# Expert weights transposed on the chip, or laid out by the host: a cross-attention and mixture-of-experts kernel

## The chip, the core and the metric

The kernel runs on one core of a Trainium2 chip. A core has five engines that run their own instruction streams and meet at semaphores: TensorE (PE in the profile, its weight loads as PEld), VectorE (DVE), ScalarE (ACT), GpSimd (POOL) and SyncE (SP), which here only issues DMAs. TensorE reads on-chip memory (SBUF) and writes PSUM, eight banks of 128 x 512 fp32. The metric is the device time of the kernel in microseconds, lower is better.

## The reference

For a batch of 4 sequences of 512 tokens of width 128:

```python
x = x + xattn(layernorm(x), ctx, ctx, mask, gamma, beta)   # 77 context rows, softmax, layernorm of the result
h = layernorm(x)
out = silu(h @ Wg_s.T) * (h @ Wu_s.T) @ Wd_s.T             # shared expert, inner width 256
probs = sigmoid(h @ Wr.T + rb)                              # 8 experts
scores, idx = top_k(probs, 2)
for e in range(8):
    out += cw[..., e] * (silu(h @ Wg[e].T) * (h @ Wu[e].T) @ Wd[e].T)   # cw: a token's two scores, else 0
x = x + out
```

Wg and Wu have the shape 8 x 256 x 128, Wd 8 x 128 x 256, all fp32. A matmul contracts over the partition axis. The up weights Wg[e] and Wu[e] are therefore needed with the width 128 on the partitions, and the down weights with the inner width on them; as they stand in memory they are the other way round.

## The kernel before, in words

There are 2048 tokens, in 4 batches of 512, and the kernel has three stages.

**Attention and routing, to about 43 us.** For each batch b the kernel normalises x, transposes it on TensorE (`turn("x", b)`, which issues four PE transposes against the identity `ident`, L990), makes the attention logits, the softmax and the values, the new x and its layernorm `h` (`h_rows`, L696), and transposes `h` (`turn("h", b)`). `router(b)` makes the router's logits in PSUM. On DVE `best`, `best_experts`, `picks` and `slots` (L710 to L752) work out for the first two batches (h = 0) in which row of a DRAM table each token lands; `places(0)` on PE (L1072, L1074) counts for them. POOL does the small roots (`x_root`, `values_root`, `x1_root`), adds beta (`add_beta`, L392) and writes the low parts of h (`remainder`, L419).

**Shared expert, about 41 to 66 us.** It has eight half steps n (two for each batch): `shared_up(n, k)` on PE, a Silu on ACT, a product on DVE, and after every second one `shared_down` (L1123). In the same stretch POOL issues 32 indirect DMAs that scatter the tokens to the table (`scatter`, L434): 16 for group 0 (the first two batches), 8 for group 1 and 8 for group 2. SP loads the first eight tiles of 128 tokens (`load`, L321) when all 16 scatters of group 0 have landed.

**Experts, about 68 to 145 us.** There are 39 steps of one tile of 128 sorted tokens: `turn_tokens` (L1202), `up` (three fp32r matmuls, L1094 to L1096), `turn_product` (L1216) and `down` (L1224) on PE, with the work of ACT and DVE between; POOL sends each result row to DRAM (`send`, L491). The last batch's `shared_down(B - 1)` stands in the order of PE after the second `turn_tokens`. At the end the two results of each token are loaded and added.

Each up weight is used as a sum of two fp32r parts, `w_hi` (a rounded copy, made on ACT) and `w_lo` (the rest, made on DVE). In the kernel before, SP loads the weights as they stand (`wg_raw`, `wu_raw`, `wd_raw`, L304 to L311). `turn_weights(at)` transposes one expert's up weights, or two experts' down weights, by four PE transposes into a PSUM bank; `take_weights(at)` on ACT copies the bank to `w_hi` (L534) or `w_down` (L536, L539), and for an up weight `split_weights(at)` on DVE subtracts `w_hi` from the bank into `w_lo` (L760). The 14 entries of `WEIGHTS` are placed by hand. The shared expert's up weights are turned at about 19 us, its down weights with the router's weights at 27 us, the down weights of experts 0 to 5 and the up weights of expert 0 at 30 us, and the remaining eight entries in the shared stage, one after most half steps. The router's weights `wr_raw` are turned along with the shared down weights into `wrT`.

`keep_warm(n, to)` issues n matmuls of ones whose result nobody uses (L1130), at places where PE would wait. The order on every engine is the order of the code; no planner moves anything. The four small loads gamma, beta, rb and wr count on one semaphore, `small_in`, on which POOL waits before `add_beta(0)` and DVE before `c_both` is made.

Of the kernel before, what the change touches and what calls it, by code (L numbers as in the profile page):

```python
# [48 lines left out]
G = 3  # L49
# [6 lines left out]
def bass_xattn_moe(nc, x, ctx_in, mask, gamma, beta, wg_s, wu_s, wd_s, wg, wu, wd, wr, rb, out):  # L56
# [3 lines left out]
    with ExitStack() as stack:  # L60
# [29 lines left out]
        wr_raw = sb("wr_raw", [E, D])  # L90
        wrT = sb("wrT", [P, E])

        wg_raw = sb("wg_raw", [P, E + 1, IC, D])
        wu_raw = sb("wu_raw", [P, E + 1, IC, D])
        wd_raw = sb("wd_raw", [P, E + 1, I])
# [91 lines left out]
        got = wg_raw[:].rearrange("p e c d -> p (e c d)")[:, 0:B * J * D].rearrange("p (b n) -> p b n", b=B)  # L187
        got2 = wu_raw[:].rearrange("p e c d -> p (e c d)")[:, 0:B * J * D].rearrange("p (b n) -> p b n", b=B)
# [24 lines left out]
        def bW(at):  # L213

            return bL[0] if at < AHEAD or at == len(WEIGHTS) - 1 else bO[min(at - AHEAD, 3)]

        def ps_cnt(g):
# [5 lines left out]
        we_in = [sem(f"we_in{n}") for n in range(E // 2)]  # L223
        c_in, small_in, ws_in = sem("c_in"), sem("small_in"), sem("ws_in")
# [5 lines left out]
        w_turned, w_taken = sem("w_turned"), sem("w_taken")  # L230
# [37 lines left out]
        WEIGHTS = ([("up", E), ("down", E), ("down", 0), ("down", 2), ("down", 4), ("up", 0), ("down", 6)]  # L268
                   + [("up", e) for e in range(1, E)])
        AHEAD = 2  # L270
        BESIDE = len(WEIGHTS) - B * IC

# [3 lines left out]
        def split(at):  # L276

            return sum(kind == "up" for kind, _ in WEIGHTS[:at])
# [9 lines left out]
        def _(sp):  # L288
# [12 lines left out]
            sp.dma_start(wr_raw[:], wr).then_inc(small_in, 16)  # L301
            for b in range(2, B):
                sp.dma_start(masks[:, b], msk[b]).then_inc(mask_in[b], 16)
            sp.dma_start(wg_raw[:, E], wg_s.rearrange("(c p) d -> p c d", p=P)).then_inc(ws_in, 16)  # L304
            sp.dma_start(wu_raw[:, E], wu_s.rearrange("(c p) d -> p c d", p=P)).then_inc(ws_in, 16)
            sp.dma_start(wd_raw[:, E], wd_s).then_inc(ws_in, 16)
            for n in range(E // 2):
                e = 2 * n
                sp.dma_start(wg_raw[:, e:e + 2], wg[e:e + 2].rearrange("e (c p) d -> p e c d", p=P)).then_inc(we_in[n], 16)
                sp.dma_start(wu_raw[:, e:e + 2], wu[e:e + 2].rearrange("e (c p) d -> p e c d", p=P)).then_inc(we_in[n], 16)  # L310
                sp.dma_start(wd_raw[:, e:e + 2], wd[e:e + 2].rearrange("e p i -> p e i")).then_inc(we_in[n], 16)  # L311
# [202 lines left out]
        def _(act):  # L514
# [15 lines left out]
            def take_weights(at):  # L530
                kind, n = WEIGHTS[at]
                act.wait_ge(w_turned, at + 1)
                if kind == "up":
                    ins = act.copy(w_hi[:, n * 2 * I:(n + 1) * 2 * I], bW(at)[:])  # L534
                elif n == E:
                    act.copy(w_down[:, n * I:(n + 1) * I], bW(at)[:, 0:I])  # L536
                    ins = act.copy(wrT[:], bW(at)[:, I:I + E])
                else:
                    ins = act.copy(w_down[:, n * I:(n + 2) * I], bW(at)[:])  # L539
                ins.then_inc(w_taken, 1)  # L540
# [41 lines left out]
            take_weights(1)  # L582
# [3 lines left out]
            take_weights(2)  # L586
            leading(1)
            take_weights(3)
            take("h", 2)
            leading(2)  # L590
            take_weights(4)
            take("h", 3)
            leading(3)
            take_weights(5)
# [7 lines left out]
            for n in range(B * IC):  # L602
                act.wait_ge(u_ps, 2 * n + 1)
                if n >= 2:
                    act.wait_ge(a_d, n - 1)
                act.activation(sgT[n % 2][:], bU(2 * n)[:], ACT.Silu).then_inc(sg_d, 1)
                if n < B * IC - 1:
                    take_weights(BESIDE + n)
                if n == B * IC - 2:
                    take_weights(BESIDE + n + 1)  # L610
                if n % IC == 0 and n > IC:
                    take_y(n // IC - 2)
# [41 lines left out]
        def _(dve):  # L654
# [99 lines left out]
            def split_weights(at):  # L754

                kind, n = WEIGHTS[at]
                if kind == "up":
                    dve.wait_ge(w_taken, at + 1)
                    cols = slice(n * 2 * I, (n + 1) * 2 * I)
                    dve.tensor_tensor(w_lo[:, cols], bW(at)[:], w_hi[:, cols].bitcast(F32), ALU.subtract).then_inc(w_split, 1)  # L760
# [58 lines left out]
            split_weights(5)  # L819
# [68 lines left out]
            for n in range(B * IC):  # L888
# [12 lines left out]
                if n < B * IC - 1:  # L901
                    split_weights(BESIDE + n)
                if n == B * IC - 2:
                    split_weights(BESIDE + n + 1)
# [79 lines left out]
        def _(pe):  # L984
# [27 lines left out]
            def turn_weights(at):  # L1012
                kind, n = WEIGHTS[at]
                pe.wait_ge(ws_in if n == E else we_in[n // 2], 48)
                if at == 0:
                    pe.wait_ge(sc_d, J * (B - 1))
                elif at == len(WEIGHTS) - 1:
                    pe.wait_ge(picks_d, G)
                elif AHEAD <= at < AHEAD + 4:
                    pe.wait_ge(x1_d, J * (B - 1 + (at - AHEAD) // 2))  # L1020
                else:
                    pe.wait_ge(w_taken, at)
                    pe.wait_ge(w_split, split(at))
                if kind == "up":
                    pieces = [w[:, n, c, :] for w in (wg_raw, wu_raw) for c in range(IC)]
                elif n == E:
                    pe.wait_ge(small_in, 64)
                    pieces = [wd_raw[:, n, c * P:(c + 1) * P] for c in range(IC)] + [wr_raw[:]]
                else:
                    pieces = [wd_raw[:, e, c * P:(c + 1) * P] for e in (n, n + 1) for c in range(IC)]  # L1030
                turn_pieces(bW(at), pieces).then_inc(w_turned, 1)

# [19 lines left out]
            def router(b):  # L1052
                h = b // 2
                pe.wait_ge(taken, nth("h", b) + 1)
                if b == 0:
                    pe.wait_ge(w_taken, AHEAD)
                    pe.wait_ge(w_split, split(AHEAD))
                    pe.wait_ge(sc_d, J * B)
# [39 lines left out]
            def shared_up(n, k):  # L1098

                b, c = n // IC, n % IC  # L1100
                if n == 0 and k == 0:
                    pe.wait_ge(x1_d, J * B)
                    pe.wait_ge(w_split, split(1))
                    pe.wait_ge(w_taken, AHEAD + 3)
# [10 lines left out]
            def shared_down(b):  # L1115
                pe.wait_ge(a_d, IC * (b + 1))
                if b == 0:
                    pe.wait_ge(taken, len(THROUGH))
                if b >= 2:
                    pe.wait_ge(y_taken, b - 1)  # L1120
# [30 lines left out]
            turn_weights(0)  # L1151
# [6 lines left out]
            turn_weights(1)  # L1158
# [18 lines left out]
            for n in range(B * IC):  # L1177
# [4 lines left out]
                if n % IC == 0 or n < IC:  # L1182
                    turn_weights(BESIDE + n)
                if n == B * IC - 2:
                    turn_weights(BESIDE + n + 1)
# [7 lines left out]
                if n % IC == 1 and n > IC:  # L1193
                    shared_down(n // IC - 1)
                    if n < B * IC - 1:
                        turn_weights(BESIDE + n)
# [38 lines left out]
            pe.wait_ge(w_taken, len(WEIGHTS))  # L1235
# [59 lines left out]
```

## Time and profile before

| | |
|---|---|
| median of 3 runs | 162.06 us |
| the runs | 160.5, 162.06 and 165.93 us |
| the profiled execution, its span | 160.4 us |
| busy: PE, PEld | 124.9 us (78%), 106.3 us (66%) |
| busy: DVE, POOL, ACT | 110.1 us (69%), 100.6 us (63%), 71.9 us (45%) |
| instructions | 3439 |
| DMA queue of SP | 19369 packets, 13.40 MB |

The profiled execution has no time of its own beside its span; the fastest timed run is 0.1 us longer than that span. A matmul that is busy is not a matmul at its peak, since ends are modelled, and the shares are means over three stages with different limits. The chain of waits, and the engines' instructions in order of time, tell more than the shares.

### The profile page before, as it was taken

The numbers are of one execution on the slowest core, as the hardware profiler recorded it, in microseconds if no ns is written. First come the engines' busy times: TensorE is split into PE (matmuls) and PEld (weight loads), VectorE is DVE, ScalarE is ACT, GpSimd is POOL, SyncE is SP. The second block draws the span as 40 slices with busy tenths as digits, with TensorE's granted clock in tenths as the row PEclk, the third lists the DMA queues.
The fourth block names the chain that finished last, engine by engine and source line by source line (L and its number), as shares of the span: only waits on it lengthen the run. The fifth ranks groups of instructions, "written<-read, shape, count | busy, mean of one in ns | idle before, by whom it ended". The sixth has DMA issues, their size and how long they took to land.

```text
span 160.4 us, 3439 instructions
## 1 busy us (share of the span) xinstructions
PE 124.9 (78%) x769; PEld 106.3 (66%) x770; DVE 110.1 (69%) x453; ACT 71.9 (45%) x229; POOL 100.6 (63%) x135
## 2 busy tenths in 40 slices
PE   7879878995999899589948993999399859992000
PEld 6679766994788687477837882888288748871000
DVE  1989789999857998455895772467367724767363
ACT  3358786566234234316634561455256623651000
POOL 7569897797277777777777777247436724577000
PEclk9999999999579999978999999599999996999555
DMA  4899921325111111262535243212313300011993
GB/s 130 228 333 308 304 73 42 90 65 163 43 51 51 51 63 58 80 158 57 147 104 178 74 112 113 61 50 87 96 33 83 88 35 16 35 49 51 320 336 143
DMA packets 21655, 18.28 MB, mean 114 GB/s; under 512 B 2576, under 2 KB 18457, under 8 KB 21641
## 3 DMA queue, kind: packets, MB, share of 16 engines
q1 hardware_dynamic: 19369, 13.40, 30.1%
q0 software_dynamic: 2272, 4.72, 8.0%
q8 instruction: 5, 0.08, 0.2%
q14 instruction: 9, 0.07, 0.1%
HBM read 10.22 MB, written 6.85 MB: 106 GB/s over the span
## 4 chain that ended last, share of the span: by engine, by line
PE 38%; POOL 16%; DVE 14%; issue 12%; DMA 12%; SPq 4%; ACT 1%; ACTq 0%; DVEq 0%; POOLq 0%
PE bank_X L1224 9%; PE bank_O L1094 7%; PE bank_O L1095 6%; PE bank_O L1096 6%; POOL table L434 6%; PE bank_O L1216 5%; DMA wu_raw<-results 4%; DMA wr_raw<-in_L_ffn_Wr 3%; POOL xb L392 2%; DVE rows L696 2%; PE bank_L L1202 2%; DMA table<-rows,slot 2%; POOL results L491 2%; DVE base L683 2%; POOL r L408 2%
## 5 line engine op out<-in xcount | busy, mean ns | idle before, releaser
L491 POOL DMA_INDIRECT results<-hT,side x39 | 37.8, 970 | 27.4 <-ACT hT L628 15.1
L434 POOL DMA_INDIRECT table<-rows,slot x32 | 31.0, 969 | 12.6 <-issue 9.1
L1094 PE MATMUL bank_O<-w_hi,hTt_hi 128*128 x39 | 20.4, 524 | 10.0 <-issue 7.6
L938 DVE COPY xs<-bank_O 128x256 f32<-128x256 f32 x39 | 16.5, 424 | 16.5 <-PE bank_O L1216 14.0
L624 ACT ACTIVATE sgT<-bank_O 128x256 f32<-128x256 f32 x39 | 15.0, 384 | 27.2 <-PE bank_O L1096 27.0
L1224 PE MATMUL bank_X<-w_down,xs 128*128 x156 | 24.9, 284 | 0.1
L1224 PEld LDWEIGHTS bank_X<-w_down,xs 128*128 128x128 f32 x156 | 21.3, 198 | 0.3 <-issue 0.3
L628 ACT ACTIVATE hT<-bank_X,side 128x128 f32<-128x128 f32 x39 | 14.3, 368 | 12.6 <-PE bank_X L1224 12.4
L932 DVE TENSOR_TENSOR xs<-sgT,bank_O 128x256 f32<-128x256 f32 x39 | 16.0, 410 | 1.8 <-ACT sgT L624 1.8
L1095 PE MATMUL bank_O<-w_lo,hTt_hi 128*128 x39 | 16.1, 414 | 0.0
L1096 PE MATMUL bank_O<-w_hi,hTt_lo 128*128 x39 | 16.1, 412 | 0.0
L1216 PE MATMUL bank_O<-ident,xs 128*128 128x128 f32 x78 | 15.5, 281 | 0.4 <-ACT hT L628 0.4
L922 DVE COPY side<-xt 128x4 f32<-128x4 f32 x39 | 7.2, 184 | 12.4 <-ACT hTt_hi L618 12.0
L1094 PEld LDWEIGHTS bank_O<-w_hi,hTt_hi 128*128 128x128 f32 x39 | 8.2, 210 | 11.1 <-issue 11.1
L1216 PEld LDWEIGHTS bank_O<-ident,xs 128*128 128x128 f32 x78 | 11.0, 144 | 6.5 <-DVE xs L932 1.3
L1202 PE MATMUL bank_L<-ident,xt 128*128 128x128 f32 x39 | 11.5, 295 | 2.3 <-DMA xt<-table 2.3
L618 ACT CAST hTt_hi<-bank_L 128x128 fp32r<-128x128 f32 x39 | 10.1, 260 | 3.8 <-PE bank_L L1202 3.6
L925 DVE TENSOR_TENSOR hTt_lo<-bank_L,hTt_hi 128x128 fp32r<-128x128 f32 x39 | 11.1, 286 | 0.0
L1096 PEld LDWEIGHTS bank_O<-w_hi,hTt_lo 128*128 128x128 f32 x39 | 7.9, 202 | 2.0
L534 ACT CAST w_hi<-bank_O 128x512 fp32r<-128x512 f32 x7 | 4.1, 586 | 11.0 <-PE bank_O L990 11.0
L1047 PE MATMUL bank_O<-c_both,pT 77*128 77x256 f32 x32 | 7.9, 390 | 1.3 <-ACT pT L525 0.7
L1094 PE MATMUL bank_O<-hT_hi,w_hi 128*128 128x512 f32 x16 | 8.1, 504 | 0.8 <-DVE xs L767 0.8
(166 smaller groups left out, 277.8 us busy)
## 6 DMA issues: line engine op xcount, KB each, us to landing
xt<-table SPq DMA_DIRECT2D x39, 66.0 KB, 2.0
xs<-in_x SPq DMA_DIRECT2D x4, 256.0 KB, 4.0
wg_raw<-in_L_ffn_Wg SPq DMA_DIRECT2D x4, 256.0 KB, 4.5
wu_raw<-in_L_ffn_Wu SPq DMA_DIRECT2D x4, 256.0 KB, 4.8
wd_raw<-in_L_ffn_Wd SPq DMA_DIRECT2D x4, 256.0 KB, 5.8
rows<-rows SPq DMA_DIRECT2D x4, 256.0 KB, 2.7
wg_raw<-results SPq DMA_DIRECT2D x4, 256.0 KB, 4.1
wu_raw<-results SPq DMA_DIRECT2D x4, 256.0 KB, 5.2
```

Of the source, the lines that this page charges most:

```text
L434: pool.indirect_dma_start(out=table, out_offset=bass.IndirectOffsetOnAxis(ap=slot[:, h, k, j:j + 1], axis=0), in_=rows[:, 2 * h + j // J, ...
L491: pool.indirect_dma_start(out=results, out_offset=bass.IndirectOffsetOnAxis(ap=side[u][:, DEST - D:DEST - D + 1].bitcast(I32), axis=0), in ...
L624: act.activation(sg[u % 2], bG[u % 2][:, 0:I], ACT.Silu).then_inc(esg_d, 1)
L628: act.activation(yt[u], bY[u % 2][:, 0:D], ACT.Copy, scale=side[u][:, SCORE - D:SCORE - D + 1]).then_inc(ey_sb, 1)
L932: dve.tensor_tensor(act_a[u % 2], sg[u % 2], bG[u % 2][:, I:2 * I], ALU.mult).then_inc(ea_d, 1)
L938: dve.tensor_copy(aT[u % 2], bS[u % 2][:, 0:I]).then_inc(eaT_d, 1)
L1094: pe.matmul(to, l_hi, r_hi, start=True, stop=False)
L1095: pe.matmul(to, l_hi, r_lo, start=False, stop=False)
L1096: return pe.matmul(to, l_lo, r_hi, start=False, stop=True)
L1202: pe.transpose(bH[u % 2][:, 0:P], xt[u][:, 0:D], ident[:]).then_inc(xh_ps, 1)
L1216: ins = pe.transpose(bS[u % 2][:, c * P:(c + 1) * P], act_a[u % 2][:, c * P:(c + 1) * P], ident[:])
L1224: ins = pe.matmul(bY[u % 2][:, 0:D], aT[u % 2][:, c * P:(c + 1) * P], w_down[:, bass.ds(e * I + c * D, D)], start=(c == 0), stop=(c == IC ...
```

## The change

The host joins Wg and Wu (with the shared expert as the ninth) to one array `w_up` with the contraction, 128, on the first axis, lays out the down weights as `w_dn` with the inner width on the first axis, and transposes the router's weights. The kernel loads `w_up` to `w_raw`, `w_dn` straight to `w_down`, and the router's weights straight to `wrT`. `turn_weights`, its PSUM banks and its waits go, with the copies of the down and router weights on ACT. `take_weights` and `split_weights` remain for the nine up weights, and now read `w_raw` in SBUF in place of a PSUM bank. The nine are placed anew: the shared expert's at the same place as before on both engines, expert 0's on ACT ahead of `take("h", 3)` and on DVE behind `slots(0)`, and the others one after each of the first seven half steps. SP issues 6 weight DMAs in place of 15. The ending reads `got` and `got2` into `w_raw`, of the same size.

```diff
-            sp.dma_start(wr_raw[:], wr).then_inc(small_in, 16)
+            sp.dma_start(wrT[:], wr).then_inc(small_in, 16)
...
-            sp.dma_start(wg_raw[:, E], wg_s.rearrange("(c p) d -> p c d", p=P)).then_inc(ws_in, 16)
-            sp.dma_start(wu_raw[:, E], wu_s.rearrange("(c p) d -> p c d", p=P)).then_inc(ws_in, 16)
-            sp.dma_start(wd_raw[:, E], wd_s).then_inc(ws_in, 16)
+            sp.dma_start(w_raw[:, columns(E)], w_up[:, columns(E)]).then_inc(ws_in, 16)
+            sp.dma_start(w_down[:], w_dn).then_inc(wd_in, 16)
             for n in range(E // 2):
...
+                two = slice(2 * n * 2 * I, (2 * n + 2) * 2 * I)
+                sp.dma_start(w_raw[:, two], w_up[:, two]).then_inc(we_in[n], 16)
...
             def take_weights(at):
-                kind, n = WEIGHTS[at]
-                act.wait_ge(w_turned, at + 1)
-                if kind == "up":
-                    ins = act.copy(w_hi[:, n * 2 * I:(n + 1) * 2 * I], bW(at)[:])
...
+                n = WEIGHTS[at]
+                act.wait_ge(ws_in if n == E else we_in[n // 2], 16)
+                act.copy(w_hi[:, columns(n)], w_raw[:, columns(n)]).then_inc(w_taken, 1)
...
             def split_weights(at):
...
-                    dve.tensor_tensor(w_lo[:, cols], bW(at)[:], w_hi[:, cols].bitcast(F32), ALU.subtract).then_inc(w_split, 1)
+                n = WEIGHTS[at]
+                dve.wait_ge(w_taken, at + 1)
+                dve.tensor_tensor(w_lo[:, columns(n)], w_raw[:, columns(n)], w_hi[:, columns(n)].bitcast(F32),
+                                  ALU.subtract).then_inc(w_split, 1)
...
             turn("p", 2)
-            turn_weights(0)
             pe.wait_ge(sc_d, J * B)
             keep_warm(WAITS[0], bL[1])
...
             turn("h", 0)
-            turn_weights(1)
             turn("h", 1)
             router(0)
             router(1)
-            turn_weights(2)
-            turn_weights(3)
-            turn_weights(4)
-            turn_weights(5)
             keep_warm(WAITS[1], bL[1])
             turn("h", 2)
...
-                if n % IC == 0 or n < IC:
-                    turn_weights(BESIDE + n)
-                if n == B * IC - 2:
-                    turn_weights(BESIDE + n + 1)
```

## Rows read from the trace of the kernel before

**Rows 1.** The chain of waits in order of time: start us, us, what.
```profile
62.32 3.74 DMA table<-rows,slot
...
66.78 2.07 DMA xt<-table
...
69.22 2.46 PE bank_X L1123 x16
71.69 0.43 PE bank_O L1094
...
73.88 0.23 PE bank_O L1096
...
90.26 0.45 PE bank_X L1224 x4
91.73 0.45 PE bank_X L1224 x4
```

**Rows 2.** POOL in order of time, the first and sixteenth scatter, [idle before it <-releaser].
```profile
43.04 1.24 POOL L434 DMA_INDIRECT table<-rows,slot  x1 [3.14 <-DVE slot L752]
...
62.32 0.95 POOL L434 DMA_INDIRECT table<-rows,slot  x1 [0.30 <-issue]
```

**Rows 3.** PE in order of time, from 30 to 70 us.
```profile
30.56 1.51 PE L990 MATMUL bank_O<-ident,wd_raw 128*128 128x128 f32 x12
...
36.66 0.63 PE L990 MATMUL bank_X<-ident,rows 128*128 128x128 f32 x4 [0.56 <-DVE rows L696]
...
40.30 0.69 PE L1072 MATMUL bank_L<-gone,before 128*128 128x64 f32 x2 [1.28 <-DVE gone L730]
...
47.03 0.38 PE L990 MATMUL bank_O<-ident,wg_raw 128*128 128x128 f32 x2
...
47.46 0.29 PE L1089 MATMUL bank_L<-gone,ones 128*128 128x8 f32 x2
...
64.31 1.95 PE L1123 MATMUL bank_X<-w_down,xs 128*128 128x128 f32 x16
68.05 0.33 PE L1202 MATMUL bank_L<-ident,xt 128*128 128x128 f32 x1 [1.79 <-DMA xt<-table]
```

**Rows 4.** POOL and DVE in order of time, around the wait for the small loads.
```profile
10.80 1.41 POOL L392 TENSOR_TENSOR xb<-xs,beta_b 128x512 f32<-128x512 f32 x1 [1.40 <-DMA wr_raw<-in_L_ffn_Wr]
...
12.57 1.54 POOL L388 TENSOR_TENSOR r<-v,minus_half 128x4 f32<-128x4 f32 x1
...
17.02 1.02 POOL L388 TENSOR_TENSOR r<-v,minus_half 128x4 f32<-128x4 f32 x1
...
12.56 0.68 DVE L798 TENSOR_TENSOR c_both<-c_both,gamma_b 77x512 f32<-77x512 f32 x1
```

**Rows 5.** DMA queues: packets, MB, share of 16 engines' span.
```profile
q1 hardware_dynamic: 19369, 13.40, 30.1%
```

**Rows 6.** DVE and POOL in order of time, around the first weight split.
```profile
25.98 0.68 DVE L760 TENSOR_TENSOR w_lo<-bank_L,w_hi 128x512 fp32r<-128x512 f32 x1
...
27.82 1.13 DVE L683 SCALAR_TENSOR_TENSOR base<-bank_O,r,xb 128x128 f32<-128x128 f32 x4
...
26.41 0.20 POOL L406 TENSOR_TENSOR v<-sq,eps 128x4 f32<-128x4 f32 x1
```

**Rows 7.** DVE and POOL in order of time, behind the last expert step.
```profile
144.71 2.51 DVE L771 TENSOR_TENSOR base<-base,xT 128x512 f32<-128x512 f32 x4
...
144.69 0.96 POOL L491 DMA_INDIRECT results<-hT,side  x1 [0.41 <-issue]
146.00 1.45 POOL L491 DMA_INDIRECT results<-hT,side  x1 [0.35 <-issue]
```

**Rows 8.** By stretch: busy us of PE, PEld, DVE, ACT, POOL, granted clock, DMA.
```profile
35.00:40.00 5.00, 3.46 (x24) 2.81 (x23) 4.95 (x34) 3.23 (x7) 4.08 (x6) 0.94 0.48 141
...
70.00:75.00 5.00, 5.00 (x23) 3.99 (x21) 2.79 (x15) 1.39 (x5) 3.78 (x5) 0.66 0.36 98
```

More of the change, by code:

```diff
@@ L53, with bass_xattn_moe @@
 PLAN = 16
-def bass_xattn_moe(nc, x, ctx_in, mask, gamma, beta, wg_s, wu_s, wd_s, wg, wu, wd, wr, rb, out):
+def bass_xattn_moe(nc, x, ctx_in, mask, gamma, beta, w_up, w_dn, wr, rb, out):
     table = nc.dram_tensor("table", [TABLE, ROW], F32).ap()
@@ L266, in bass_xattn_moe, with columns @@
                    ("p", 2), ("p", 3), ("h", 0), ("h", 1), ("h", 2), ("h", 3)]
[L268 to L271, printed above, removed]
+        WEIGHTS = [E] + list(range(E))
         def nth(kind, n):
             return THROUGH.index((kind, n))
-        def split(at):
-            return sum(kind == "up" for kind, _ in WEIGHTS[:at])
+        def columns(e):
+            return slice(e * 2 * I, (e + 1) * 2 * I)
         def stage(i, n):
@@ L818, in _ @@
             slots(0)
-            split_weights(5)
+            split_weights(1)
             def plan_picks(g):
@@ L1273, in _, with laid_out @@
                 down(*stage(0, s - 3)[:2], e[s - 3 - lead])
-_INS = ['x', 'ctx_1024', 'mask_BxSxS2_ik1', 'L0_xattn_gamma', 'L0_xattn_beta', 'L0_ffn_Wg_s', 'L0_ffn_Wu_s', 'L0_ffn_Wd_s',
-        'L0_ffn_Wg', 'L0_ffn_Wu', 'L0_ffn_Wd', 'L0_ffn_Wr', 'L0_ffn_rb']
+def laid_out(inputs):
+    import numpy as np
+    both = [np.concatenate([inputs["L0_ffn_Wg"], inputs["L0_ffn_Wu"]], axis=1),
+            np.concatenate([inputs["L0_ffn_Wg_s"], inputs["L0_ffn_Wu_s"]], axis=0)[None]]
+    up = np.concatenate(both, axis=0)
+    down = np.concatenate([inputs["L0_ffn_Wd"], inputs["L0_ffn_Wd_s"][None]], axis=0)
+    return {
+        "x": inputs["x"], "ctx": inputs["ctx_1024"], "mask": inputs["mask_BxSxS2_ik1"],
+        "gamma": inputs["L0_xattn_gamma"], "beta": inputs["L0_xattn_beta"],
+        "w_up": up.transpose(2, 0, 1).reshape(D, (E + 1) * 2 * I),
+        "w_dn": down.reshape(E + 1, D, IC, P).transpose(3, 0, 2, 1).reshape(P, (E + 1) * I),
+        "wr": inputs["L0_ffn_Wr"].T, "rb": inputs["L0_ffn_rb"],
+    }
 def kernel(**inputs):
@@ L1286 @@
     arrays, args = {}, []
-    for name in _INS:
-        a = np.ascontiguousarray(inputs[name])
+    for name, value in laid_out({k: np.asarray(v) for k, v in inputs.items()}).items():
+        a = np.ascontiguousarray(value)
         arrays[f"in_{name}"] = a
```

76 lines of the change are left out of this document (13 added, 63 removed).

## The prediction

> **What bounds the kernel now.** I read the chain of waits first, in order of time, then each engine in order of time at the joints that the chain shows. In the chain the reader is to see a handover at 62 to 69 us [rows 1]: the last of the 16 scatters of group 0 lands 3.74 us after its start, a load of the first token tile takes 2.07 us, and only then PE goes on. POOL's own list [rows 2] shows why it is that late: the first scatter starts at 43.04 us, once `slots(0)` on DVE is done, and the sixteenth at 62.32, 15 steps of 1.29 us, with only 0.30 us of issue ahead of each. The start of the expert stage is thus slots(0) plus 16 scatters plus a landing and a load. PE has its shared stage beside that. Its list [rows 3] shows the last shared matmuls ready at 64.31 + 1.95 = 66.26 us and then 1.79 us of idle time that a token load ends. From there the experts run at PE's pace, a step each 1.47 us (91.73 - 90.26 [rows 1]), so whatever delays their start delays the end by as much.
>
> **What the change takes away, and why I cost it at nothing.** One turn of up weights takes PE 0.43 us (47.03 to 47.46 [rows 3]). In the shared stage seven of these go and one turn of down weights, which cost PE some 0.7 us at the lower clock (an estimate: 0.43 us and a half more): 7 x 0.43 + 0.7 = 3.7 us. PE would then be done near 62.5 instead of 66.3 us, and would wait for the same token tile, whose time POOL sets. The cover is POOL's chain; were it gone, 3.7 us would be the prize. Before 43 us PE loses another 2.8 us of turns (1.51 us for 12 of them at 30.56 [rows 3], two up turns of 0.43 and the first down turn with the router's weights, some 0.4). None of it was waited for by what leads to slots(0): ahead of `turn("h", 3)` and `places(0)` PE idles 0.56 and 1.28 us until DVE has its rows and counts [rows 3]. The ACT copies that go stood beside the same DVE work. The six larger weight DMAs are issued by SP ahead of anything that it must wait for, and the weights are used after 20 us: nothing. The new waits are for those loads alone (ACT's copies for the up weights, the first `shared_down` for the down weights, `router(0)` for the small loads, which are in before 10.8 us [rows 4]); what is queued behind them is the shared stage, so they cost nothing unless a load is late by over ten microseconds. Expert 0's copy on ACT now stands ahead of `take("h", 3)`; its cover is the wait for turn("h", 3), which starts only at 36.66 us [rows 3], and without that cover it would cost the copy itself.
>
> **What it adds, term by term.**
> 1. The router's weights now go in as 128 rows of 32 bytes, not 8 rows of 512. They are the last of the four small loads for which POOL idles 1.40 us before adding beta [rows 4], and POOL's list is then full up to 22 us. The mean packet of SP's queue took 0.301 x 160.4 us x 16 / 19369 = 40 ns [rows 5]; 128 packets are 8 for each of 16 engines, so 0.32 us above, and below nothing, as the bytes are the same and the load still stands behind the same x tile. I take 0.15 us, the middle, since short packets should lie under the mean.
> 2. `split_weights(0)` subtracts two SBUF operands in place of a PSUM bank and one in SBUF. Where DVE ran such a form, `c_both` at 12.56 us, a small root on POOL that started 0.01 us later took 1.54 us, against 1.02 us for the same root at 17.02 [rows 4]: it waited for the rest of the DVE instruction. The first split ends near 26.6 us, POOL's next small step starts at 26.41, on the way to the root for which DVE waits at 27.82 [rows 6]. So 0.15 to 0.2 us if only the remainder is waited for, 0.52 above, nothing below: 0.15 us.
> 3. PE goes into the end of the attention with less work, so the granted clock may fall from 2.4 to 1.2 GHz earlier than before. It now falls just ahead of 40 us, after a stretch with 3.46 us of PE work in five [rows 8]; with the turns gone the stretch before it looks like that too. From turn("h", 3) at 36.66 to the end of the router PE needs 2.36 us (40.30 - 1.28 - 36.66 [rows 3]); doubled, that is 1.08 us past its slack of 1.28. Nothing below, since DVE leads there: I take 0.2 us, near the end that the slack favours.
> 4. Eight splits (expert 0's behind slots(0), seven in the half steps) now run with two SBUF operands beside the 16 scatters. The nearest row is behind the last step, where four such DVE instructions of 0.63 us each run beside POOL's sends [rows 7]: the send that starts in the midst of them takes 1.45 us, the one that started just ahead of the first 0.96. A scatter that starts inside a split would so wait for the rest of it. Scatters start every 1.26 us (0.96 + 0.30), so a split of 0.6 us catches one in 0.6 / 1.26 = 48 of 100 cases, for 0.3 us in the mean: 8 x 0.48 x 0.3 = 1.15 us. Ends: nothing, and 8 x 0.49 = 3.9 us. I take 1.15, by the row.
> The Trainium skill ("SBUF — State Buffer", section "Who interferes with whom") says that a DVE instruction with two SBUF inputs contends with a GpSimd instruction that reads SBUF, but that tensor_tensor was not seen to stall a DMA issued from there. By that sentence this term would be zero and the sum 1.3; the 1.45 us row speaks against it.
> 5. The clock at the start of the expert stage. PE's idle time before its first token tile grows from 1.79 to some 5.5 us. Before, 1.79 us of idle already brought 1.2 GHz in the next five us (0.66 granted [rows 8]): the matmul of 0.23 us takes 0.43, and the last `shared_down`, which stands behind the second token tile, 2.46 us against 1.95 [rows 1, 3]. If it starts at 1.2 GHz it takes 3.9, 1.4 us more, and three more up matmuls at 0.20 us each make 2.0. If the low stretch lies wholly in the idle time, 0.5 us of `shared_down` and four up matmuls (0.8) come back: -1.3. I take +0.8, nearer to the upper end, because the idle time that was seen to bring the low clock is the shorter one.
>
> The sum is 0.15 + 0.15 + 0.2 + 1.15 + 0.8 = 2.45 us on the profiled execution's 160.4: 162.85. That execution stands at the fastest of the three runs, the median is 1.66 us above it, and the changed kernel will be judged by a median too. I add a third of that distance: **163.4 us**.
>
> **The rivals.**
> - *The splits stop the scatters outright* (slower). Place: POOL, 43 to 62 us. Splits and scatters could fall into step, since both wait on the same half steps. With six of eight hits at 0.49 us term 4 is 2.9, the sum 4.2 and the time 165.2; with all eight 166.1. It decides from four hits on: 2.0 + 1.3 = 3.3 us, over 2% of 160.4. For it: the 1.45 us row. Against it: DVE already runs short instructions on two SBUF operands there, and the sixteenth scatter still starts within 0.1 us of where an undisturbed row of them would put it (43.04 + 1.24 + 0.30 + 14 x 1.26 = 62.22, and 62.32 was read [rows 2]). 24%.
> - *No contention and no clock loss* (no change). A send's start beside a subtract was seen once only, and the long low stretch may fall into the idle time. Terms 1 to 3 leave 0.5 us: 160.9, or 161.4 with the same third. This is the case to which the skill's sentence belongs. 14%.
> - *PE sets the end after all* (faster). If scatters wait for something that PE releases, or the token load does, the 3.7 us of the shared stage come off: 156.7. Against it: the 0.30 us between scatters is issue, and PE waits for a DMA at 68.05 [rows 2, 3]. 8%.
> - *The forecast*, as summed. 54%.
>
> **How the numbers follow.** The forecast alone reaches from 161.2 to 165 us, its terms moved within their ends. With the second rival below it and most of the first above it, the range is 160.4 to 166.2, which leaves out the third rival (8%), the far end of the first and a few disturbed cases. What a measurement of this kernel can tell from no change is about 2%, 3.2 us. Faster: the third rival, 8%. Slower: the first rival, 24%, and the upper tenth of the forecast, 5%: 29%. Within: 63%.
>
> **What would show it.** In the changed kernel's trace: POOL's first scatter still near 43 us, later by 0.3 to 0.7; the interval between first and sixteenth longer than 19.28 us, with single scatters of 1.2 to 1.5 us, each beside a DVE split; PE idle from about 62 us until the first token tile; the last shared_down near 3.9 us with the granted clock at 0.5. Steps of 1.47 us after that, as before. It would be wrong if all scatters stay at 0.96 us (term 4), if POOL's wait before adding beta shrinks (term 1), or if the first token tile arrives earlier than 68 us, which nothing above allows.

## The result, and the profile after

The changed kernel takes **165.13 us** (median of 4 runs, 164.47 to 166.8), the kernel before 161.28 us (4 runs, 160.28 to 165.93). The ratio is **1.025**, 95% interval 1.0153 to 1.0347: slower by 1.5 to 3.5%. Some executions of either kernel are disturbed, slower at a lower granted clock; the ratios leave those out, the medians do not.

The changed profile has a span of 162.7 us against 160.4, and busy times of PE 122.8 us (before 124.9), DVE 108.0 (110.1), ACT 69.9 (71.9) and POOL 100.6 (100.6). Each engine has as much to do as before or less, and the end is 2.3 us later. What grew is time at the low clock: the mean granted clock is 0.870 after and 0.910 before.

In the page after, the row of TensorE's granted clock (40 slices of 4.07 us, tenths of full speed) and SP's queue read:

```profile
PEclk9999999855599999559996999689999996999555
q1 hardware_dynamic: 14361, 13.40, 26.6%
```

Slices nine to eleven, about 33 to 45 us, hold the 5s that matter. The queue moves the same 13.40 MB in 14361 packets instead of 19369 [rows 5], and the time does not fall with it.

**The end of the attention** is where the first loss stands. PE after, in order of time (start us, us, engine, line, what, idle time before it and its releaser):

```profile
30.42 1.14 PE L1079 MATMUL bank_L<-ones 128*128 128x128 f32 x8
33.09 1.09 PE L961 MATMUL bank_X<-ident,rows 128*128 128x128 f32 x4 [1.54 <-DVE rows L670]
33.97 1.92 PE L1079 MATMUL bank_L<-ones 128*128 128x128 f32 x8
...
36.43 1.88 PE L1011 MATMUL bank_L<-wrT,hT 128*128 128x8 f32 x8
38.16 1.09 PE L961 MATMUL bank_X<-ident,rows 128*128 128x128 f32 x4
...
40.33 1.71 PE L1011 MATMUL bank_L<-wrT,hT 128*128 128x8 f32 x8
41.89 0.67 PE L1021 MATMUL bank_L<-gone,before 128*128 128x64 f32 x2
42.35 0.63 PE L1023 MATMUL bank_L<-gone,ones 128*128 128x64 f32 x2
```

The four transposes of `turn("h", 2)` and `turn("h", 3)` take 1.09 us each time; before, the same four took 0.63 [rows 3]. The clock fell to 1.2 GHz at 31.6 us, where it had fallen at 39.4 before, and rose only at 45.3. Where the row of weight turns stood before (1.51 us at 30.56 [rows 3]) there are now the ones and then 1.54 us of idle time. `turn("h", 3)` starts at 38.16 instead of 36.66, with no idle time ahead of it where 0.56 us had been [rows 3].

DVE and POOL after, in order of time, around slots(0) and the scatters:

```profile
38.43 0.36 DVE L701 TENSOR_TENSOR pick<-pick_e,expert 128x64 f32<-128x64 f32 x2
...
43.02 0.23 DVE L720 TENSOR_TENSOR at<-bank_L,region 128x64 f32<-128x64 f32 x1 [3.00 <-PE bank_L L1023]
```

```profile
44.27 1.40 POOL L421 DMA_INDIRECT table<-rows,slot  x1 [2.40 <-DVE slot L726]
...
51.03 1.06 POOL L421 DMA_INDIRECT table<-rows,slot  x1 [0.30 <-issue]
...
63.95 0.95 POOL L421 DMA_INDIRECT table<-rows,slot  x1 [0.30 <-issue]
```

DVE is done with its own counting by 40.03 us and waits 3.00 us for PE's `places(0)`. Before, it was PE that waited there, 1.28 us for DVE [rows 3]. The first scatter starts at 44.27 instead of 43.04 [rows 2], and the sixteenth 19.68 us behind it, where it had been 19.28.

**The start of the experts** is the second place. PE after:

```profile
61.11 1.95 PE L1072 MATMUL bank_X<-w_down,xs 128*128 128x128 f32 x16
68.28 0.48 PE L1139 MATMUL bank_L<-ident,xt 128*128 128x128 f32 x1 [5.22 <-DMA xt<-table]
69.26 0.47 PE L1139 MATMUL bank_L<-ident,xt 128*128 128x128 f32 x1 [0.51 <-DMA xt<-table]
69.53 3.41 PE L1072 MATMUL bank_X<-w_down,xs 128*128 128x128 f32 x16
72.69 0.48 PE L1043 MATMUL bank_O<-w_hi,hTt_hi 128*128 x1
```

And PE before:

```profile
68.90 0.33 PE L1202 MATMUL bank_L<-ident,xt 128*128 128x128 f32 x1 [0.52 <-DMA xt<-table]
69.06 2.63 PE L1123 MATMUL bank_X<-w_down,xs 128*128 128x128 f32 x16
71.34 0.77 PE L1094 MATMUL bank_O<-w_hi,hTt_hi 128*128 x1
```

PE ends its shared work 3.2 us earlier than before (63.06 against 66.26 [rows 3]) and gives all of it to a wait: 5.22 us instead of 1.79, 3.43 more. Most of the turns' time in the shared stage, 3.7 us by the prediction's estimate, is there. The granted clock now falls inside this wait, at 65.8 us, and stays at 1.2 GHz to 72.6; before, it fell at 70.2 and rose at 73.6. The last shared_down so takes 3.41 us instead of 2.63 (2.46 in the chain of waits [rows 1], which counts it from the end of the tile), and the first up matmul starts 1.35 us later than before.

The account of these two executions: first scatter +1.23; from it to the sixteenth +0.40; from there to the first token tile -1.40 (5.73 to 4.33 us); from the first tile to the second +0.13; from the second to the first up matmul +0.99 (2.44 to 3.43 us); from there to the end +0.95 (89.06 to 90.01 us). The sum is +2.30.

### The profile page after: what moved, and what is told of

It is laid out like the page before. It is cut to its first block, busy times and chain, and to the rows that moved or that the text cites. A ratio compares the mean times of both kernels' runs of the same rounds, so it can differ in the third digit from the quotient of the medians.

```text
span 162.7 us, 3296 instructions
## 1 busy us (share of the span) xinstructions
PE 122.8 (75%) x714; PEld 104.9 (64%) x715; DVE 108.0 (66%) x453; ACT 69.9 (43%) x223; POOL 100.6 (62%) x135
## 3 DMA queue, kind: packets, MB, share of 16 engines
q1 hardware_dynamic: 14361, 13.40, 26.6%
## 4 chain that ended last, share of the span: by engine, by line
PE 38%; POOL 16%; DVE 14%; issue 13%; DMA 11%; SPq 4%; ACT 1%; DVEq 0%; POOLq 0%; ACTq 0%
PE bank_X L1161 9%; POOL table L421 6%; PE bank_O L1043 6%; PE bank_O L1045 5%; PE bank_O L1044 5%; PE bank_O L1153 5%; DMA wrT<-in_wr 4%; DMA w_raw<-results 3%; POOL results L478 3%; POOL xb L379 2%; PE bank_L L1139 2%; PE bank_L L1011 2%; DVE base L657 2%; PE bank_X L1072 2%; POOL r L395 2%
## 5 line engine op out<-in xcount | busy, mean ns | idle before, releaser
L421 POOL DMA_INDIRECT table<-rows,slot x32 | 31.4, 981 | 11.9 <-issue 9.1
L1043 PE MATMUL bank_O<-w_hi,hTt_hi 128*128 x39 | 19.6, 503 | 10.2 <-issue 7.7
L1161 PE MATMUL bank_X<-w_down,xs 128*128 x156 | 25.9, 293 | 0.1
L1161 PEld LDWEIGHTS bank_X<-w_down,xs 128*128 128x128 f32 x156 | 22.6, 209 | 0.3 <-issue 0.3
L1153 PE MATMUL bank_O<-ident,xs 128*128 128x128 f32 x78 | 16.1, 290 | 0.6 <-ACT hT L602 0.4
L1045 PE MATMUL bank_O<-w_hi,hTt_lo 128*128 x39 | 16.1, 413 | 0.0
L1139 PEld LDWEIGHTS bank_L<-ident,xt 128*128 128x128 f32 x39 | 6.0, 153 | 6.4 <-DMA xt<-table 6.2
L1072 PE MATMUL bank_X<-w_down,xs 128*128 128x128 f32 x64 | 9.3, 309 | 0.0
L1072 PEld LDWEIGHTS bank_X<-w_down,xs 128*128 128x128 f32 x64 | 9.2, 225 | 0.2
```

The lines of the kernel that those rows point to most:

```text
L421: pool.indirect_dma_start(out=table, out_offset=bass.IndirectOffsetOnAxis(ap=slot[:, h, k, j:j + 1], axis=0), in_=rows[:, 2 * h + j // J, ...
L1043: pe.matmul(to, l_hi, r_hi, start=True, stop=False)
L1045: return pe.matmul(to, l_lo, r_hi, start=False, stop=True)
L1072: ins = pe.matmul(bY[b % 2][:, j * D:(j + 1) * D], prodT[(b % 2) * IC + c][:, j * P:(j + 1) * P], w_down[:, E * I + c * D:E * I + (c + 1) ...
L1139: pe.transpose(bH[u % 2][:, 0:P], xt[u][:, 0:D], ident[:]).then_inc(xh_ps, 1)
L1153: ins = pe.transpose(bS[u % 2][:, c * P:(c + 1) * P], act_a[u % 2][:, c * P:(c + 1) * P], ident[:])
```

## The experiments

Ratios are against the kernel before, run on the same chip. The edits ran in three groups, each on a chip of its own: the larger amounts of ones with the late splits; the smaller amounts; and the last three kernels, the only group with the changed kernel beside it. Across groups the ratios are to be compared, not the times. `keep_warm(n)` issues n matmuls of ones, as in the kernel.

### More ones in the attention's tail

If the low clock there is the loss, work that nobody needs, put where the turns were, gets it back.

```diff
-            keep_warm(WAITS[0], bL[1])
+            keep_warm(WAITS[0] + 4, bL[1])
...
             turn("h", 0)
+            keep_warm(3, bL[1])
             turn("h", 1)
...
-            keep_warm(WAITS[1], bL[1])
+            keep_warm(WAITS[1] + 16, bL[1])
             turn("h", 2)
```

> The changed kernel with 23 matmuls of ones at the places before 43 us where 23 weight transposes went (4 after the wait for the attention scores, 3 after turn(h, 0), 16 after router(1)). Theory A (PE's clock in the tail of the attention): the granted clock stays at 2.4 GHz until after turn(h, 3) as in the kernel before, places(0) is ready 1.2 us earlier, POOL's first scatter starts near 43.0 us and not 44.27, and the time falls by about 1.2 us against the changed kernel's 165.1, to some 164 us. Rival B (the splits that read two SBUF operands hold up POOL): the first scatter stays at 44.3 us, since it is held by the split behind slots(0), and the time stays near 165 us.

Measured: 163.51 us, ratio 1.010 (1.0007 to 1.0194). The amount was mis-sized: each matmul of ones stands as two records, so the row of 20 is 40, and part of it ran at 1.2 GHz (31.5 to 34.9 us). PE of this kernel:

```profile
30.33 6.34 PE L1079 MATMUL bank_L<-ones 128*128 128x128 f32 x40
36.50 0.60 PE L961 MATMUL bank_X<-ident,rows 128*128 128x128 f32 x4
```

They delay `turn("h", 2)` to 36.50 us (33.09 in the changed kernel). Even so the first scatter came at 43.56 instead of 44.27, since what followed ran at 2.4 GHz until 41.7 us. Half the amount:

```diff
-            keep_warm(WAITS[0] + 4, bL[1])
+            keep_warm(WAITS[0] + 2, bL[1])
-            keep_warm(3, bL[1])
+            keep_warm(2, bL[1])
-            keep_warm(WAITS[1] + 16, bL[1])
+            keep_warm(WAITS[1] + 8, bL[1])
```

> As the first experiment, with half the matmuls of ones in the tail (2, 2 and 8 more): each of them runs as two passes of 0.11 us, so that run had put 6.2 us of them ahead of turn(h, 2) and kept the attention waiting. Theory A: clock 2.4 GHz up to turn(h, 3), nothing waits for the ones, first scatter at 43.0 us, about 1.2 us less than the changed kernel: near 163.5 us. If the first scatter is at 43.0 us and the time does not follow, the later stages have taken the gain back.

Measured: 162.99 us, **ratio 1.0045** (0.9998 to 1.0093). PE of this kernel:

```profile
31.67 2.92 PE L1079 MATMUL bank_L<-ones 128*128 128x128 f32 x24
34.44 0.60 PE L961 MATMUL bank_X<-ident,rows 128*128 128x128 f32 x4
...
37.57 0.63 PE L961 MATMUL bank_X<-ident,rows 128*128 128x128 f32 x4 [0.29 <-DVE rows L670]
...
41.20 0.49 PE L1021 MATMUL bank_L<-gone,before 128*128 128x64 f32 x2 [1.27 <-DVE gone L704]
```

This execution took 163.81 us, longer than the median, and its first scatter starts at 43.96 us, not at 43.0, since the rows of the last batch themselves are 0.9 us later than before. The picture of before is back all the same: PE waits for DVE ahead of `turn("h", 3)` and of `places(0)` (0.29 and 1.27 us), and slots(0) ends 6.2 us behind the rows of the last batch, as before (36.52 to 42.74), against 7.6 in the changed profile (36.38 to 43.97; here 37.42 to 43.65). By the two ratios, 1.025 and 1.0045, twelve matmuls of ones take back most of the loss with nothing else touched; but the changed kernel was not run beside this one, and in the last group, where it was, the same ones with late splits take back about half.

### The splits behind the scatters

```diff
-                if 2 + n < len(WEIGHTS):
-                    split_weights(2 + n)
...
+            for late in range(2, len(WEIGHTS)):
+                split_weights(late)
```

> The changed kernel with the splits of experts 1 to 7 moved on DVE behind the last product of the shared stage, into DVE's idle time ahead of the first token tile, so that only one of eight runs beside the 16 scatters. Theory B by the forecast's term 4: the interval from first to sixteenth scatter falls by 1.15 us. By the changed kernel's trace, where it is 19.68 us against 19.28 before, it can fall by 0.4 us only, and the time by 0.4 us, which the timing hardly tells from nothing. No scatter is then longer than 0.96 us but the first.

Measured: 164.41 us, ratio 1.0167 (1.0075 to 1.0259). POOL of this kernel:

```profile
44.67 1.40 POOL L421 DMA_INDIRECT table<-rows,slot  x1 [2.39 <-DVE slot L726]
...
51.43 0.96 POOL L421 DMA_INDIRECT table<-rows,slot  x1 [0.30 <-issue]
...
64.07 0.96 POOL L421 DMA_INDIRECT table<-rows,slot  x1 [0.30 <-issue]
```

Every scatter behind the first takes 0.95 or 0.96 us and the interval is 19.40 instead of 19.68, so in the changed profile the seven splits cost the scatters at most 0.28 us. The first, beside expert 0's split which stays where it was, still takes 1.40 us against 1.24 [rows 2]. The tail stayed at 1.2 GHz from 30.3 to 47.4 us, and the first scatter came at 44.67. The interval of the ratio is too wide to tell this kernel's time from the changed one's; the scatters' own rows have to settle the size.

They show a cost that depends on where in a split a scatter starts. In the kernel with 18 ones ahead of the first tile (below) the splits stand where the changed kernel has them, and the interval is 19.41 all the same. Nor do late splits always keep clear of the scatters. They follow one another without a gap, here from 61.58 to 66.05 us, and the three scatters that start within that row (62.80, 64.07 and 65.33 us) take 0.96 us each. In the kernel with all three edits in the smaller amounts (below) the row stands from 57.98 to 62.39, and POOL has in it

```profile
58.14 1.36 POOL L421 DMA_INDIRECT table<-rows,slot  x1 [0.30 <-issue]
```

In each of the two kernels below that add ones at the loop's entry or right behind the shared stage, two scatters in the row take 1.26 to 1.50 us.

### Ones ahead of the first token tile

```diff
             e = experts(0, PEEL - 1)
+            keep_warm(40, bL[1])
             for s in range(PEEL):
```

> The changed kernel with 40 matmuls of ones (4.4 us at 2.4 GHz) in PE's idle time ahead of the first token tile. Theory A (the clock at the start of the experts): the last shared_down takes 1.95 us in place of 3.2, the first up product comes about 1.2 us earlier, and the time falls by 1.0 to 1.7 us. Rival C: the first steps are held by DVE and its planning, so that PE's gain of 1.2 us is waited away by step 8 (85.4 us in the changed kernel), and the time stays within 0.4 us. The first scatter stays at 44.3 us under both.

Measured: 165.24 us, ratio 1.0217 (1.0125 to 1.031). Forty take 9.17 us (`x80` in the trace) and the first tile is turned at 72.74 us, 4.5 us late; yet the first up matmul is only 2.0 us later than in the changed kernel (74.66 against 72.69), since shared_down takes 1.95. With 18 in place of 40:

> As the second experiment, with 18 matmuls of ones (36 passes, 4.0 us) ahead of the first token tile, so that they end before it comes at 68.3 us. Theory A: the last shared_down runs at 2.4 GHz in 1.95 us, the first up product is 1.2 us earlier, and the time falls by about 1.2 us to some 164 us. Rival C: DVE's planning waits it away by step 8 and the time stays near 165 us.

Measured: 165.52 us, ratio 1.0098 (1.003 to 1.0166). PE of this kernel:

```profile
65.22 4.26 PE L1079 MATMUL bank_L<-ones 128*128 128x128 f32 x36 [1.11 <-issue]
69.32 0.50 PE L1139 MATMUL bank_L<-ident,xt 128*128 128x128 f32 x2
69.65 1.96 PE L1072 MATMUL bank_X<-w_down,xs 128*128 128x128 f32 x16
71.36 0.48 PE L1043 MATMUL bank_O<-w_hi,hTt_hi 128*128 x1
```

The tail is as bad as in the changed kernel (first scatter at 44.35), the first tile is 1.0 us later, and still the first up matmul is 1.33 us earlier and the span 160.9 instead of 162.7. So the clock at the start of the experts is a loss of its own in the changed kernel, beside the tail's.

### The edits together

Tail, late splits and ones ahead of the first tile in one kernel, the diffs as above, first with the larger amounts of ones (4, 3 and 16 in the tail, 40 ahead of the tile), then with the smaller (2, 2 and 8, and 18):

> All three edits together: warm matmuls in the tail of the attention and ahead of the first token tile, and late splits. If each loss is separate: 1.2 + 1.2 + 0.4 = 2.8 us less than the changed kernel, some 162.3 us, a ratio to the kernel before of about 1.005. If it stays above 1.015, something else of the change costs time, and I would look behind step 8, where the changed kernel's clock falls once more.

> Ones in the tail and ahead of the first token tile in the smaller numbers, and the splits of experts 1 to 7 behind the last product. If the three losses are separate, 1.2 + 1.2 + 0.3 us less than the changed kernel: about 162.4 us, level with the kernel before. If it stays at 1.015 or above, a loss of the change is left that these three do not touch.

Measured: 168.67 us, ratio 1.0419 (1.0325 to 1.0512), with the larger amounts, and 165.57 us, ratio 1.0265 (1.0213 to 1.0318), with the smaller. PE of the second:

```profile
57.13 1.95 PE L1072 MATMUL bank_X<-w_down,xs 128*128 128x128 f32 x16
63.81 6.47 PE L1079 MATMUL bank_L<-ones 128*128 128x128 f32 x36 [4.74 <-issue]
70.11 0.38 PE L1140 MATMUL bank_L<-ident,xt 128*128 128x128 f32 x2
```

The tail is good here (first scatter 42.48 us), and the time is no better than the changed kernel's. PE's wait for the last split stands ahead of the ones; the late splits end only at 62.39 us, the ones start at 63.81, the clock has fallen in the 4.74 us of waiting and stays low to 68.4, so most of the ones run at 1.2 GHz, and the first tile waits for them until 70.11. The two edits get in each other's way. A fourth of the kind, this one with ones also where PE enters its loop over the later steps, was meant for a low stretch that the changed profile shows behind the eighth step (86.2 to 89.6 us):

```diff
+            pe.wait_ge(el_sb, PEEL - 1)
+            keep_warm(5, bL[0])
             with pe.Fori(0, ROUNDS) as i:
```

> The kernel with all three, and 5 more matmuls of ones (1.1 us) between step 7 and the loop over steps, where PE waits 2.5 us for DVE and where the changed kernel's clock fell to 1.2 GHz for 3.4 us. If that fall is what the sum lacks, up to 1.7 us less than the kernel with the three; if the fall there only comes in some runs, its effect is under 1 us and not to be told from nothing.

Measured: 165.99 us, ratio 1.0122 (1.0041 to 1.0204). That ratio is 1.4% below the 1.0265 of the same kernel without these five ones, on the same chip and from few runs. Its profiled execution lost time ahead of all this (low clock from 16.0 to 26.3 us) and can't show where the gain arose, so what that stretch costs stays open.

### Tail and late splits, with the changed kernel beside them

The first kernel has the smaller tail ones and the late splits, the diffs as above; the second is the changed kernel without an edit; the third is the first with one line more:

```diff
             pe.wait_ge(picks_d, G)
+            keep_warm(32, bL[1])
             pe.wait_ge(w_split, E + 1)
```

> The changed kernel with the two edits that did not get in each other's way: the smaller set of extra ones at the end of the attention (2, 2 and 8 more) and the seven late splits of the expert weights moved behind the last half step on DVE; no ones ahead of the first token tile. Theory (the loss is the low clock in the attention tail, with a small rest from the splits beside the scatters): slots(0) is done about 6.2 us after the rows of the last batch as before the change, the first scatter starts 1 us or more earlier than in the changed kernel, the sixteenth 19.4 us after it, and the time is 162 to 162.8 us, within 0.5% of the kernel before. Rival (splits stop the scatters and the clock is a side show): no gain over the late splits alone, 1.017 of the kernel before. Second rival (the clock at the start of the experts is the loss): as the first, since nothing is done for it here.

> The changed kernel as it is, on the same chip beside the two others, as their yardstick. Expected by every theory: 1.02 to 1.03 of the kernel before, 164.5 to 166 us, the first scatter above 44 us and the granted clock at 1.2 GHz for most of 31 to 46 us.

> The first of these three with 32 ones more on PE right behind the shared stage, ahead of its wait for the last split, in about 7 us of idle time there (59 to 66 us), so that nothing waits for them. Theory that the clock at the start of the experts costs 1 us or more: the last shared_down takes 1.95 us, the first up matmul comes 1.4 us earlier than without them, and the time is 0.8 to 1.4 us less than without them. Rival: DVE and ACT set the first steps, and of the gain at the first up matmul 0.5 us or less is left at the eighth step and at the end.

Measured, in this order: **162.01 us**, ratio 1.0099 (1.0048 to 1.015); 164.11 us, ratio 1.021 (1.0149 to 1.027); 162.84 us, ratio 1.0123 (1.0058 to 1.0187); the kernel before 161.58 us. The first is 2.1 us faster than the changed kernel on the same chip, and its time is the one foretold; by the ratio it keeps a loss of 0.5 to 1.5%, where the tail's theory had said within 0.5%. So about half of the 2.1% that the changed kernel loses on this chip is back, and the start of the experts, for which nothing was done, still stands as a loss: the last shared_down takes 3.62 us here. Its slots(0) is done 6.2 us after the rows, its first scatter starts at 43.14 us and its sixteenth 19.46 later. No version beat the kernel before.

The second missed what all theories expected of its profile, and that made it the most telling of the three. PE, then POOL, of this execution of the unchanged changed kernel:

```profile
33.47 1.06 PE L961 MATMUL bank_X<-ident,rows 128*128 128x128 f32 x4
...
37.26 0.63 PE L961 MATMUL bank_X<-ident,rows 128*128 128x128 f32 x4
...
40.72 0.43 PE L1023 MATMUL bank_L<-gone,ones 128*128 128x64 f32 x2 [0.83 <-DVE gone L713]
```

```profile
42.44 1.40 POOL L421 DMA_INDIRECT table<-rows,slot  x1 [1.85 <-DVE slot L726]
...
62.12 0.96 POOL L421 DMA_INDIRECT table<-rows,slot  x1 [0.31 <-issue]
```

Here the low stretch ran from 28.9 to 35.7 us only. `places(0)` waits for DVE again, slots(0) is done 5.85 us after the rows, and the first scatter starts at 42.44, 1.83 us earlier than in the other profile of the same program. The span is 160.6 instead of 162.7. This execution took 162.35 us at a mean granted clock of 0.898; the five others took 163.89 to 165.68 at 0.866 to 0.877, which fits the long stretch, but they have no trace. The interval between the scatters, 19.68, is the same in both.

The third gives no gain over the first: its fastest run took 161.29 us and that of the first 161.39. Its shared_down took 1.95 us as expected, but its profiled execution lost time at the front (low clock from 16.1 to 26.3 us), and its ones, 64 records in 7.31 us, ended at 72.03 us, some 1.2 us after the first tile could have started (an estimate: the sixteenth scatter at 66.39 plus the 4.4 us of the changed kernel). So here too something waited for the ones. Whether the gain was lost to that or given back further on isn't settled.

### The kernel before, a second time

> The kernel before, profiled a second time, for two readings that so far rest on one execution of it. The landing of the sixteenth scatter took 3.74 us there, beside an instruction load on a DMA engine, and about 2.3 us in the changed kernel. Theory (the load belongs to the place in the program): 3.5 us or more again, and the first token tile on PE 5.5 us or more behind the start of the sixteenth scatter. Rival (it fell there by chance): 2.2 to 2.4 us, and 4.3 to 4.5. Second reading: the attention tail keeps 2.4 GHz until places(0), slots(0) is done 6.2 us after the rows of the last batch and the first scatter starts near 43 us; if the tail of the kernel before can be as late as that of the changed one, 44 us or more.

Measured: 160.85 us, span 159.1, in the profiled run; one more run of the same program beside it took 165.6. POOL's sixteenth scatter starts at 61.94 and lands within 2.28 us, not 3.74 [rows 1]. In the first trace the queue for instructions has one packet of 16 KB between 63 and 64 us, inside that landing; in the second one between 64 and 65, inside the load of the first tile; the changed kernel's two traces have none from 56 to 69 us. From the sixteenth scatter to the first tile it is 5.73 and 4.81 us before, 4.33 and 4.39 after. So the load meets the handover in both traces of the kernel before and in neither of the changed one's. That it is what made the landing or the load longer is read from their standing together and wasn't tested; the difference is 1.4 us in the first pair and 0.4 in the second.

In the tail, PE of this execution:

```profile
31.20 2.80 PE L990 MATMUL bank_O<-ident,wd_raw 128*128 128x128 f32 x12
...
38.16 0.64 PE L990 MATMUL bank_X<-ident,rows 128*128 128x128 f32 x4
```

The clock falls here too, from 31.1 to 34.5 us: the turns run at 1.2 GHz (2.80 us for the 12 that took 1.51 [rows 3]) and `turn("h", 3)` is late, but it runs at 2.4 GHz, and the first scatter starts at 42.68. A fall in the tail is nothing new; new is that it lasts. Five traces show the changed kernel or one of its variants without extra ones in the tail. In four of them `places(0)` still runs at 1.2 GHz (low from 31.6 to 45.3, 31.4 to 45.1, 30.3 to 47.4 and 30.9 to 48.0 us) and the first scatter starts at 43.73 to 44.67; the fifth is the exception shown above. Of the seven traces with extra ones in the tail none has more than 3.5 us of low clock between 28 and 41 us.

The second pair of executions, in which both tails recover in time, gives the account without the tail: first scatter -0.24; to the sixteenth +0.42; to the first tile -0.42; to the second tile +0.36; to the first up matmul +1.08 (2.47 to 3.55 us); to the end +0.30. The sum is +1.50 us, 160.6 against 159.1: about as much as the kernel with the tail's ones and the late splits still loses.

## Why the prediction was right or wrong

The direction of the sum, the range and the places held; its parts did not all. Against 163.4 us stand 165.13, inside the range of 160.4 to 166.2 and 1.7 above the forecast. The likeliest outcome was given as a change of under 2%; the ratio's interval, 1.5 to 3.5%, leaves open whether it came.

- **What bounds the kernel, and the turns at nothing.** Right for the turns' own time. The first tile still waits for a DMA, PE's wait there grew from 1.79 to 5.22 us (5.5 foretold), PE was done at 63.06 (62.5), and none of what PE saved in the shared stage reached the end.
- **Term 1, the router's weights.** Seen and without effect. POOL waits 1.58 instead of 1.40 us [rows 4] and adds beta 0.19 later (0.15 foretold), but the root behind it takes 1.33 instead of 1.54, and DVE starts its `base` steps earlier, the second group at 22.73 us after and 22.88 before.
- **Term 2, the first split.** Seen and without effect. POOL's step beside it takes 0.32 instead of 0.20 us [rows 6], near the 0.15, and DVE's next step starts at 27.69, which is 0.13 earlier than before.

POOL and DVE after, at these two places:

```profile
10.99 1.28 POOL L379 TENSOR_TENSOR xb<-xs,beta_b 128x512 f32<-128x512 f32 x1 [1.58 <-DMA wrT<-in_wr]
...
12.62 1.33 POOL L375 TENSOR_TENSOR r<-v,minus_half 128x4 f32<-128x4 f32 x1
...
26.25 0.32 POOL L393 TENSOR_TENSOR v<-sq,eps 128x4 f32<-128x4 f32 x1
```

```profile
27.69 1.13 DVE L657 SCALAR_TENSOR_TENSOR base<-bank_O,r,xb 128x128 f32<-128x128 f32 x4
```

- **Term 3, the clock in the tail, is the step that failed.** The mechanism was right, its size was not: 0.2 taken, 1.08 as the upper end, 1.23 measured at the first scatter in the first pair, where 0.3 to 0.7 was foretold from all terms (and about nothing where the stretch ends in time). The bound counted PE's work from `turn("h", 3)` on, because the fall stood just ahead of 40 us. The longer low stretch also takes in what comes before: from the start of `turn("h", 2)` to that of `turn("h", 3)` it is 38.16 - 33.09 = 5.07 us after, and 37.79 - 35.09 = 2.70 us at 2.4 GHz with late splits and ones. PE's slack was gone before the part that I had doubled began. And the claim that what PE loses before 43 us was waited for by nobody holds for the turns' time, not for what the turns did to the clock.
- **Term 4, splits beside scatters.** Over-sized: 1.15 taken, 0.40 measured, at most 0.28 of it from the seven splits in the half steps and the rest from expert 0's. What was mis-sized is the mean cost of a hit, put at 0.3 us: in the two traces of the changed kernel the scatters that start inside one of the seven splits take 0.05 to 0.13 us longer than 0.96, all of them starting in its second half, and the 1.06 us at 51.03 stands beside DVE's counting and no split. Behind the first scatter none of the 16 in the first changed profile reaches the 1.2 to 1.5 us foretold. The send of 1.45 us [rows 7] is not a wrong row, but an upper end: in a row of splits without a gap scatters take from 0.96 to 1.50 us. The Trainium skill ("SBUF — State Buffer", section "Who interferes with whom") has tensor_tensor not stalling a DMA issued from GpSimd. The changed kernel comes near to that; the scatters of 1.26 to 1.50 us speak against it.
- **Term 5, the clock at the start of the experts.** Right in kind: 0.8 taken, +0.99 and +1.08 from the second tile to the first up matmul in the two pairs, and shared_down at 3.41 and 3.62 us (3.9 foretold). The 18 ones ahead of the first tile take 1.33 us off the first up matmul and, one execution against one, 1.8 us off the span; together with the tail's ones and the late splits such ones gave nothing more, so how much of this term adds to the tail's isn't settled. The two kinds of ones without the late splits were not run together.
- **What was not in the sum.** The instruction load that no longer meets the first tile (-1.40 in the first pair), and +0.95 behind the first up matmul, where the changed profile has three low stretches before 140 us and the one before has two. In the second pair, with two on each side, it is +0.30. Whether the stretches are the cause wasn't tested. That the load is the cause of the -1.40 wasn't either.
- **The base.** I put the sum on 160.4 us, the span, as if the execution took no longer and were the fastest of the three. The changed kernel's runs give times and spans side by side (164.47 and 162.7, 165.67 and 163.9): 1.8 us lie outside the span, so the profiled execution took some 162.1 us and was most likely the median one. On 160.4 + 1.8 the same sum of 2.45 would have been 164.6, with no third of a distance to add.
- **The rivals.** Splits that stop the scatters fell (+0.40, not 2.9). Their 165.2 us is the number nearest to 165.13, but by luck, since the time was lost elsewhere. The kernel whose end PE sets fell too, and so did the one without any clock loss.

## What to carry to other kernels

Work on an engine off the critical path can still earn its keep by what it does to the clock of the work behind it: before taking matmuls out of a stretch, look at where the granted clock falls next, count everything from there on at half speed, and compare that with the slack; the fall can come earlier than it did. Where such work goes, put cheap ones in its place, count them by their records in the trace, and end them ahead of the data that they wait beside. Take a second trace of both kernels before explaining a difference of 1%: here the same program's tail differed by 1.8 us between two executions.

## What the runs showed of the hardware that I had not expected

- A PE that is busy is not a PE at speed. By stretch after (busy us of PE, PEld, DVE, ACT, POOL, granted clock, DMA):

```profile
35.00:40.00 5.00, 5.00 (x22) 4.44 (x21) 4.79 (x39) 1.65 (x4) 2.66 (x5) 0.50 0.48 143
70.00:75.00 5.00, 4.80 (x26) 4.12 (x25) 2.51 (x15) 1.10 (x5) 3.83 (x4) 0.74 0.34 95
```

From 35 to 40 us PE is busy 5.00 of 5 us at half speed, with 22 matmuls; before it was busy 3.46 us with 24 at 0.94 [rows 8]. The added busy time is the low clock itself.
- A matmul of ones, 128 x 128 in fp32, stands in the trace as two records; 12 of them take 2.92 us at 2.4 GHz.
- The two `pick` instructions of DVE's counting take four times as long while POOL writes the low parts of h. DVE after and in the kernel with the smaller ones in the tail: 0.36 us above for `pick`, with POOL's last such step at 40.60 us, and here, with it at 39.55:

```profile
39.47 1.42 DVE L701 TENSOR_TENSOR pick<-pick_e,expert 128x64 f32<-128x64 f32 x2
```

The late PE of the changed kernel so gave DVE 1.1 us, which it then waited away. The 6.2 us from the rows to slots(0) in the first trace of the kernel before hold this 1.1 us too; in its second trace, without it, they are 5.8.
